# Low halves by a three-operand subtraction, a split correction product, and one input load moved across a phase boundary

## What was changed

The hit mask and its helpers are made twice, on partitions 0 to 63 and 64 to 127; the table is split into a high half (first 64 partitions) and a low half (last 64), both float32r, and one float32r product over 128 rows takes the place of the float32 product over 64. In the scan phase the two subtractions that make low halves become `scalar_tensor_tensor` with a multiplication by 1.0. The load of the last quarter of the second sequence's input leaves the first phase; the scan phase asks for it in two halves after its first loads of B and C. The cut diff:

```diff
-        hit = m.sb("hit", [N_IDS, 2, P])
+        table_hl = m.sb("table_hl", [2 * N_IDS, H], F32R)
+        hit = m.sb("hit", [2 * N_IDS, 2, P], F32R)
...
-                if t in range(NT - TT, NT):
+                if t in range(NT - TT, NT - 1):
                     v = t - (NT - TT)
...
                 for c in range(2):
                     mm = pe.matmul(p_tab[:, 512 * c:512 * c + 512], hit[:, i % 2, :],
-                                   table[:, 512 * c:512 * c + 512], start=True, stop=True)
+                                   table_hl[:, 512 * c:512 * c + 512], start=True, stop=True)
...
             act.wait_ge(chain, 1)
+            act.wait_ge(table_ok, 3)
+            nc.scalar.copy(table_hl[:], table[:]).then_inc(table_ok, 1)
...
-            dve.tensor_scalar(table[:], p_tab[0:N_IDS, :], first[:, 1:2], None, ALU.mult).then_inc(table_ok, 1)
+            dve.tensor_scalar(table[:], p_tab[:, :], first[:, 1:2], None, ALU.mult).then_inc(table_ok, 1)
+            dve.wait_ge(table_ok, 4)
+            dve.tensor_tensor(table_hl[N_IDS:, :], table[N_IDS:, :], table_hl[N_IDS:, :], ALU.subtract).then_inc(table_ok, 1)
...
             load_w(0, 2, raw=True)
             load_c(0, 1, again=False)
+
+            for half in range(2):
+                at = slice(KH // 2 * half, KH // 2 * (half + 1))
+                sp.dma_start(xln[:, TT - 1, :, at].bitcast(F32), scr["xln"][2 * TT - 1][:, :, at]).then_inc(xln_ld[half], 16)
             load_small(1, 1)
...
-                dve.tensor_tensor(dt_hl[0:R, 1], xn[0:R, :], dt_hl[0:R, 0], ALU.subtract).then_inc(norm_ok, 1)
+                dve.scalar_tensor_tensor(dt_hl[0:R, 1], xn[0:R, :], 1.0, dt_hl[0:R, 0],
+                                         op0=ALU.mult, op1=ALU.subtract).then_inc(norm_ok, 1)
...
-                dve.tensor_tensor(w[:, s, 1, at], raw_w[:], w[:, s, 0, at], ALU.subtract).then_inc(wlo_ok, 1)
+                dve.scalar_tensor_tensor(w[:, s, 1, at], raw_w[:], 1.0, w[:, s, 0, at],
+                                         op0=ALU.mult, op1=ALU.subtract).then_inc(wlo_ok, 1)
```

More of the change, by code:

```diff
@@ L86, in first_phase @@
         m = Mem(nc, ctx, "emb")
-        ids_row = m.sb("ids_row", [N_IDS, BATCH * L], I32)
+        ids_row = m.sb("ids_row", [2 * N_IDS, BATCH * L], I32)
         tok_col = m.sb("tok_col", [P, NT], I32)
@@ L91, in first_phase @@
         row_of = m.sb("row_of", [P, NT], U32)
[L92 to L96, removed]
+        id_col = m.sb("id_col", [2 * N_IDS, 1], I32)
+        id_row = m.sb("id_row", [2 * N_IDS, N_IDS], I32)
+        same = m.sb("same", [2 * N_IDS, N_IDS])
+        lower = m.sb("lower", [2 * N_IDS, N_IDS])
+        first = m.sb("first", [2 * N_IDS, 2])
         tw = m.sb("tw", [P, KH, N_IDS])
@@ L100, in first_phase @@
         bw = m.sb("bw", [INNER + 1, H])
-        hid = m.sb("hid", [INNER + 1, N_IDS])
-        table = m.sb("table", [N_IDS, H])
+        hid = m.sb("hid", [INNER + 1, 2, N_IDS])
+        table = m.sb("table", [2 * N_IDS, H])
+        table_hl = m.sb("table_hl", [2 * N_IDS, H], F32R)
         ident = m.sb("ident", [P, P])
-        diff = m.sb("diff", [N_IDS, 2, P], I32)
-        hit = m.sb("hit", [N_IDS, 2, P])
+        diff = m.sb("diff", [2 * N_IDS, 2, P], I32)
+        hit = m.sb("hit", [2 * N_IDS, 2, P], F32R)
         row = m.sb("row", [P, TT, 1], U32)
@@ L165, in first_phase @@
         block = ctx.enter_context(nc.Block())
-        N_CONST = 13
+        N_CONST = 15
         begin, last = TT, NT - 3
@@ L184, in _ @@
             for dst, src in (
-                (ids_row[:], io["tok_row"].partition_broadcast(N_IDS).rearrange("p a n -> p (a n)")),
-                (id_row[:], io["ids_row"].partition_broadcast(N_IDS).rearrange("p a n -> p (a n)")),
-                (tok_col[:], io["tok_col"]), (id_col[:], io["ids_col"]), (lower[:], io["lower"]),
+                (ids_row[:], io["tok_row"].partition_broadcast(2 * N_IDS).rearrange("p a n -> p (a n)")),
+                (id_row[:], io["ids_row"].partition_broadcast(2 * N_IDS).rearrange("p a n -> p (a n)")),
+                (tok_col[:], io["tok_col"]),
+                (id_col[0:N_IDS, :], io["ids_col"]), (id_col[N_IDS:, :], io["ids_col"]),
+                (lower[0:N_IDS, :], io["lower"]), (lower[N_IDS:, :], io["lower"]),
                 (tw[:], io["tw"]), (aw[:], io["aw"]), (ab[:], io["ab"]),
@@ L242, in _ @@
             sp.wait_ge(wdt_ok, 34)
-            sp.wait_ge(wx_ld, 32 + 16 * TT)
+            sp.wait_ge(wx_ld, 32 + 16 * (TT - 1))
         @block.gpsimd
@@ L259, in _ @@
             mm.then_inc(table_ok, 1)
-            pe.wait_ge(hid_ok, 2)
+            pe.wait_ge(hid_ok, 3)
             for c in range(2):
-                mm = pe.matmul(p_tab[0:N_IDS, 512 * c:512 * c + 512], hid[:, :], bw[:, 512 * c:512 * c + 512],
+                mm = pe.matmul(p_tab[:, 512 * c:512 * c + 512], hid[:].rearrange("r e n -> r (e n)"),
+                               bw[:, 512 * c:512 * c + 512],
                                start=True, stop=True)
             mm.then_inc(table_ok, 1)
-            pe.wait_ge(table_ok, 3)
+            pe.wait_ge(table_ok, 5)
             def correct(i):
@@ L326, in _ @@
             act.wait_ge(hid_ok, 1)
-            nc.scalar.activation(hid[0:INNER, :], p_tab[0:INNER, 0:N_IDS], ACT.Identity,
-                                 bias=ab[:, 0:1]).then_inc(hid_ok, 1)
+            for e in range(2):
+                nc.scalar.activation(hid[0:INNER, e, :], p_tab[0:INNER, 0:N_IDS], ACT.Identity,
+                                     bias=ab[:, 0:1]).then_inc(hid_ok, 1)
             act.wait_ge(chain, 1)
+            act.wait_ge(table_ok, 3)
+            nc.scalar.copy(table_hl[:], table[:]).then_inc(table_ok, 1)
             def deviation(i):
@@ L407, in mask @@
                 dve.tensor_tensor(diff[:, s], ids_row[:, P * i:P * i + P],
-                                  id_col[:, 0:1].to_broadcast([N_IDS, P]), ALU.bitwise_xor).then_inc(chain, 1)
+                                  id_col[:, 0:1].to_broadcast([2 * N_IDS, P]), ALU.bitwise_xor).then_inc(chain, 1)
                 dve.wait_ge(chain, link)
@@ L416, in _ @@
                 find_row(i)
-            dve.tensor_tensor(id_row[:], id_row[:], id_col[:, 0:1].to_broadcast([N_IDS, N_IDS]),
+            dve.tensor_tensor(id_row[:], id_row[:], id_col[:, 0:1].to_broadcast([2 * N_IDS, N_IDS]),
                               ALU.bitwise_xor).then_inc(chain, 1)
@@ L744, in _ @@
                 sp.sem_inc(w_st[s], 16)
-                sp.sem_inc(xln_ld[s], 32 * TT)
+                sp.sem_inc(xln_ld[s], 32 * TT - 16)
             sp.sem_inc(g_st, 16 * (DONE + 1))
```

## What the kernel has to compute

```python
# embedding
base = orig_W[input_ids]
h = trainable_W @ A_w.T + A_b                  # 64 x 16
delta_table = h @ B_w.T + B_b                  # 64 x 1024
out = base + where(mask, delta_table[idx], 0)  # idx: which of the 64 ids
# Mamba block on layernorm(h)
u, gate = split(x @ W_in.T)
u = silu(conv4(u) + conv_b)
dt, B, C = split(u @ Wx.T)                     # each RMS-normed
delta = softplus(dt @ Wdt.T + dt_bias)
state = exp(delta * A) * state + (delta * u) * B
y = sum_n(state * C) + u * D
h = h + (y * silu(gate)) @ W_out.T
# feed-forward block on layernorm(h)
h = h + experts(h)                             # 16 of 64 gated, rank 8
```

## Baseline

| what | value |
|---|---|
| median of 3 runs | 4924.0 us (4922.88 to 4931.89) |
| profiled execution | 4935.52 us, span 4933.7 us |
| TensorE busy | 4511.8 us, 91% of the span |
| VectorE busy | 4060.6 us, 82% |
| GpSimd busy | 3216.2 us, 65% |
| ScalarE busy | 2701.6 us, 55% |
| mean granted clock | 0.967 |

### One profiled run, no edit

The page is one execution under the profiler, slowest core; times in us unless marked ns, Lnnn a source line. Parts: engine busy times, 40 slices in busy tenths (PEclk is TensorE's granted clock), DMA queues, the critical chain, the costliest instruction groups (busy, mean ns, idle before and its releaser), DMA issues. The chain is left out here.

```text
span 4933.7 us, 70433 instructions
## 1 busy us (share of the span) xinstructions
PE 4511.8 (91%) x22732; PEld 3487.7 (71%) x22732; DVE 4060.6 (82%) x3218; ACT 2701.6 (55%) x4809; POOL 3216.2 (65%) x1444
## 2 busy tenths in 40 slices
PE   8968888999999999999999999987676999998999
PEld 3446666777777777777777777766564888887998
DVE  6869999999999999999999999999995333334554
ACT  3456676777777677777677777765553111111111
POOL 1148888999999899899999999999992000000000
PEclk9989999999999999999999999998888999998999
DMA  8974446335444543643453364363345545552221
GB/s 272 323 283 138 153 157 248 143 136 211 158 143 144 217 143 129 233 144 135 167 203 140 130 236 143 132 223 138 132 139 186 147 139 148 146 142 92 77 85 68
DMA packets 375304, 804.50 MB, mean 163 GB/s; under 512 B 63243, under 2 KB 205227, under 8 KB 353612
## 3 DMA queue, kind: packets, MB, share of 16 engines
q1 hardware_dynamic: 365964, 769.40, 45.5%
q0 software_dynamic: 4608, 16.78, 1.1%
q10 hardware_dynamic: 4608, 16.78, 0.8%
HBM read 583.16 MB, written 219.69 MB: 163 GB/s over the span
## 5 line engine op out<-in xcount | busy, mean ns | idle before, releaser
L826 POOL TENSOR_TENSOR ssm_db<-ssm_du,ssm_b_all 128x1024 f32<-128x1024 f32 x1024 | 2420.1, 2396 | 55.9 <-DVE ssm_da L1177 23.6
L1177 DVE TENSOR_TENSOR_SCAN ssm_da<-ssm_da,ssm_db 128x1024 f32<-128x1024 f32 x768 | 1753.6, 2283 | 30.3 <-ACT ssm_da L1030 26.1
L872 PE MATMUL ssm_p_in<-xln_in,ssm_w 128*128 128x512 f32 x5712 | 1470.9, 410 | 38.8 <-ACT ssm_u_new L1054 38.6
L1030 ACT ACTIVATE ssm_da<-ssm_delta,ssm_par 128x511 f32<-128x511 f32 x2048 | 1328.1, 680 | 0.2 <-issue 0.2
L872 PEld LDWEIGHTS ssm_p_in<-xln_in,ssm_w 128*128 128x128 f32 x5712 | 1080.1, 193 | 310.9 <-issue 83.6
L891 PE MATMUL ssm_p_y<-ssm_ident,ssm_h 128*128 128x128 f32 x8192 | 1071.9, 282 | 176.6 <-POOL ssm_h L833 173.5
L891 PEld LDWEIGHTS ssm_p_y<-ssm_ident,ssm_h 128*128 128x128 f32 x8192 | 968.7, 146 | 341.4 <-POOL ssm_h L833 225.4
L1187 DVE TENSOR_TENSOR ssm_h<-ssm_da,ssm_c_all 128x1024 f32<-128x1024 f32 x768 | 940.3, 1224 | 35.0 <-PE ssm_p_y L891 8.8
L1337 PE MATMUL out_p_o<-out_wo_hl,out_y_hl 128*128 128x512 f32 x3072 | 701.5, 391 | 33.2 <-DVE out_wo_hl L1408 23.3
L833 POOL TENSOR_TENSOR ssm_h<-ssm_h,ssm_c_all 128x1024 f32<-128x1024 f32 x256 | 618.3, 2415 | 166.3 <-DVE ssm_h L1177 166.3
L1337 PEld LDWEIGHTS out_p_o<-out_wo_hl,out_y_hl 128*128 128x128 f32 x3072 | 578.4, 188 | 156.8 <-issue 32.4
(11 more groups left out here) (150 smaller groups left out, 3460.2 us busy)
## 6 DMA issues: line engine op xcount, KB each, us to landing
ssm_w<-w_scratch SPq DMA_DIRECT2D x112, 2048.0 KB, 8.1
xln_scratch<-emb_xhl SPq DMA_DIRECT2D x32, 1024.0 KB, 5.6
ssm_u<-u_scratch SPq DMA_DIRECT2D x128, 256.0 KB, 2.9
ssm_b_all<-bc_scratch SPq DMA_DIRECT2D x64, 512.0 KB, 7.3
ssm_c_all<-bc_scratch SPq DMA_DIRECT2D x64, 512.0 KB, 10.2
ssm_taps<-in_taps SPq DMA_DIRECT2D x128, 256.0 KB, 8.3
w_scratch<-ssm_w SPq DMA_DIRECT2D x16, 2048.0 KB, 8.7
y_scratch<-ssm_y SPq DMA_DIRECT2D x128, 256.0 KB, 3.1
```

The source lines that it names most:

```text
L826: pool.tensor_tensor(db[:, j % DR], du[:, s:s + 1, :].to_broadcast([P, G, L]), b_all[:, G * j:G * j + G, :], ALU.mult).then_inc(db_ok, 1)
L872: mm = pe.matmul(bank[:].rearrange("p (t n) -> p t n", t=TT), w[:, s, a, at:at + P], xln[:, :, c, k, :], start=(k == 0 and n_ == 0), stop= ...
L1030: a = nc.scalar.activation(da[:, j % 2, n_, 1:L], delta[:, s, 1:L], ACT.Exp, scale=par[:, s, G * j + n_:G * j + n_ + 1])
L1177: dve.tensor_tensor_scan(at.rearrange("p n l -> p (n l)"), da[:, j % 2].rearrange("p n l -> p (n l)"), db[:, j % DR].rearrange("p n l -> p ...
```

## Expected

The prediction took TensorE, then the DMA engines, to bound the embedding phase and VectorE the first sequence's scan. Its sum was 4924 - 17 (product) - 13 (low halves) = 4894 us, with the load at 0; range 4856 to 4917.

## Timing with the edit

The kernel needs nearly the same time, 0.45% less.

The changed kernel takes 4901.3 us (median of 5 runs, 4899.1 to 4905.0) against 4922.9 us (4919.6 to 4931.9): 21.6 us less, a ratio of 0.9955 with a 95% interval of 0.9941 to 0.9968. The profiled execution after has a span of 4903.2 us.

The account below looks back on a forecast made before the run.

Parts of the forecast that it names:

- TensorE bounds the phase: Embedding phase: TensorE busy 30.00 of 30.00 us; a shorter correction product removes about 1.5 us from each of 32 tiles, 47 us.
- not all of its saving reaches the end: Embedding phase: of 47 us taken off TensorE, only about 14 to 18 us reach the end; 17 taken.
- the expected 0.5 us: Embedding phase, correction product: two one-pass float32r products at 0.25 us each, in place of 1.98 us a token tile.
- the DMA engines are that next limit: Embedding phase: with TensorE freed, DMA shares of 0.91 to 0.98 rise over some 200 us, gaining 17 us.
- moving the last quarter's load cancels out: Phase end and scan start: 1 MB leaves the drain and precedes the scan's first B and C loads; 0 us, within 3.
- the prediction's no-gain case: DMA already sets the tile pace, subtractions wait as before, the moved megabyte delays first B groups about 3 us: 4925 us.
- the three-operand form wins a third of the low halves' wait: First sequence's scan, VectorE: the three-operand subtraction escapes a third of the waiting beside GpSimd, 13 us.
- no gain: First sequence's scan: three-operand subtractions wait just as long, giving 4907 us; held nearly as likely as the third.

## Afterwards

### Why the prediction was right, and where it was not

The main cause of the measured 21.6 us is the correction product of the first phase. TensorE was busy for 30.00 of 30 us in the steady part of that phase, and the product in two-pass float32 took 1.98 us of every token tile there. With the split float32r product alone, and nothing else of the change, the kernel took 4904.6 us against 4922.7 us, and the first phase ended at 271.8 instead of 293.8 us.

**That TensorE bounds the phase and that not all of its saving reaches the end: right, but for the first tiles.** The prediction took 1.5 us off each of 32 token tiles, 47 us in all; 22 us reached the end. The product did not shrink to the expected 0.5 us: in the steady part TensorE's next product started 0.5 to 1.0 us after it, where it had been 1.9 us. And TensorE did not bound all 32 tiles: from 20 to 50 us it was busy for only 25.13 of 30 us in the kernel before, and from the third to the eighth tile VectorE's additions of the correction follow at 6.7 us in both kernels. By the eighth tile the changed kernel leads by 2.7 us, and the last 24 tiles bring 18.3 us, about half of their share of the 47 us; the rest goes to the product's larger size and to the next limit, in shares that no run separates. Making the table's high and low halves puts a ScalarE copy and a VectorE subtraction ahead of the first product, which starts at 22.2 us instead of 19.2. The prediction left that out, and it cost next to nothing: VectorE's first addition starts 0.4 us later, its second already 1.7 us earlier.

**That the DMA engines are that next limit: wrong.** The prediction took the room left to the DMA engines, busy for 0.91 to 0.98 of the time, as the gain. Their share of 0.99 and 1.00 after the change looks like it, but with the stores of the embedding left out, a fifth of the phase's bytes, the DMA share fell from 0.95 to 0.80, and the phase ended 2.1 us earlier. These 2.1 us lie ahead of the 14th token tile, where VectorE with the stores waits 2.5 us in all for two of them to land; from there to the last tile it took 134.80 us without the stores and 134.83 us with them. With three convolution taps of VectorE left out instead, the phase ended 13.6 us earlier. The new limit is VectorE, which stood at 27.24 of 30 us after the change and works through its tiles in order. The size taken for the gain by way of the DMA share, 17 us, was 5 us short of the 22 us measured for the phase. The sum behind it does not hold either: raising shares of 0.91 and 0.98 to 1 over 200 us gives 18 and 4 us, not 14 to 18. That 17 us came near is luck.

**That moving the last quarter's load cancels out: right.** Alone it gave a ratio of 0.9998 (interval 0.9989 to 1.0007). The first scan starts 1.9 us earlier, and the third scan, held by GpSimd, whose B group now lands behind the moved megabyte, 0.7 us later than before. The delay of the first B groups, about 3 us in the prediction's no-gain case, came as 2.6 us (10.05 instead of 7.42 us from the first scan to the third).

**That the three-operand form wins a third of the low halves' wait, 13 us: wrong, it wins nothing.** The prediction said that no row shows this and held no gain for nearly as likely. With the subtractions put back to two operands the changed kernel took 4901.5 us, with three 4901.3 us, and the 32 subtractions that make the low halves of the weights took 1846 and 1849 ns on average. The step failed twice. The form does not matter: both streams come from SBUF either way, and the instruction waits beside GpSimd either way (2.5 us where it starts during a product of GpSimd; 1.20 us where it starts ahead of one, and then that product takes 3.25 instead of 2.4 us). The Trainium skill, page "SBUF — State Buffer", section "Who interferes with whom", states that a VectorE instruction with two SBUF inputs contends with a GpSimd instruction that reads SBUF; by that rule a constant as a third operand would change nothing, and these two runs agree. And the wait itself was read too large: the mean of 2278 ns before contains three waits of 7.2 us, 21.5 us together, that belong to that one execution. With 2.5 us in their place the mean would be 1.84 us (1.82 to 1.85 us in the other traces), and the whole wait some 20 us instead of 34. None of the three other traces with the two-operand form has a wait of over 2.9 us. The profiled execution before took 4935.5 us against a median of 4922.9 us. Set against a trace of the kernel before with only the load moved, it loses 14.0 us over the three waits: the profile had shown a price that the median does not pay.

The total, 4894 us, was 7 us low: 5 us too little for the product and 13 us too much for the low halves. That the two errors partly cancel is luck.

### What to carry to other kernels

Where TensorE was full, turning a small float32 product into a split float32r one over twice the rows paid up to the next engine's load, and that engine was found by taking work from each candidate, not from busy shares: a DMA share of 1.00 was no limit here, a VectorE share of 0.91 was. Rewriting a two-input subtraction with a third, constant operand left its wait beside GpSimd as it was; VectorE's product of the same size with one input in PSUM shows no such wait in these traces (1223 to 1228 ns throughout). Before pricing a mean, look at its spread, and at whether the profiled execution is longer than the median.

### What was not expected of the hardware

VectorE's subtraction with two SBUF inputs, beside GpSimd's stream of products, ended within 2.9 us in six of the seven traces, but three of 32 took 7.1 to 7.2 us in one execution of the kernel before. The one at 447.49 us outlasted the GpSimd products that started at 448.93 and 451.24 us, by their rows in that trace:

```profile
447.49 7.21 DVE L1209 TENSOR_TENSOR ssm_w<-ssm_raw_w,ssm_w 128x1024 fp32r<-128x1024 f32 x1
...
448.93 2.37 POOL L826 TENSOR_TENSOR ssm_db<-ssm_du,ssm_b_all 128x1024 f32<-128x1024 f32 x1
...
451.24 2.37 POOL L833 TENSOR_TENSOR ssm_h<-ssm_h,ssm_c_all 128x1024 f32<-128x1024 f32 x1
```

It ends 1.1 us after the second of these products. An ordinary one of 2.5 us ends 1.1 us after the GpSimd product in which it started. So GpSimd can go first more than once in a row, in some executions and not in others. What decides it stays open.
